# An LSTM with residual on one core: the cell from i*g to h computed in two halves of 64 columns

## The diff under test

The elementwise work from i*g to hT_hi (ig, c, the transpose to cT, tanh, the scaled hT_hi) is issued in two halves, columns 0 to 63 and 64 to 127, each with a semaphore increment of its own. The semaphores of these operations count two per step. In the first product of the h part, TensorE waits for the first half before block kc = 0 and for the second before kc = 2. f*c, the transpose to oT, hT, hT_lo and the output are made whole as before. In the first 7 steps ScalarE and VectorE use halves up to tanhcT, and hT is made whole.

```diff
--- before.py
+++ after.py
@@ -33,6 +33,7 @@
     NXA = NA // XM
     PIECE = 1024
     NP = KC * W // PIECE
+    halves = [slice(0, HS // 2), slice(HS // 2, HS)]
     TINY = 2.0 ** -48
     EXPONENT = 0x7F800000
 
@@ -176,8 +177,11 @@
                 product(u, x_lo, w_hi[0], u * XC, False)
 
             def h_part(t, u):
-                pe.wait_ge(hi_ready, t - N32 + 1)
-                product(u, hT_hi, w_hi[1], 0, False)
+                for kc in range(KC):
+                    if kc % 2 == 0:
+
+                        pe.wait_ge(hi_ready, 2 * (t - N32) + kc // 2 + 1)
+                    product_kc(u, hT_hi, w_hi[1], 0, kc, False)
                 product(u, hT_hi, w_lo[1], 0, False)
                 pe.wait_ge(lo_ready, t - N32 + 1)
                 product(u, hT_lo, w_hi[1], 0, True).then_inc(z_done, 1)
@@ -243,8 +247,9 @@
                 nc.scalar.activation(g[:, :], z[u][:, 3 * HS:4 * HS], ACT.Tanh, scale=unscale).then_inc(g_ready, 1)
                 nc.scalar.activation(ifo[:, 2 * HS:3 * HS], z[u][:, 2 * HS:3 * HS], ACT.Sigmoid,
                                      scale=unscale).then_inc(o_ready, 1)
-                act.wait_ge(cT_ready, t + 1)
-                nc.scalar.activation(tanhcT[:, :], cT[:, :], ACT.Tanh).then_inc(tanhc_ready, 1)
+                for k, s in enumerate(halves):
+                    act.wait_ge(cT_ready, 2 * t + k + 1)
+                    nc.scalar.activation(tanhcT[:, s], cT[:, s], ACT.Tanh).then_inc(tanhc_ready, 1)
 
             def seed(u, scale):
                 nc.scalar.activation(z[u][:, :], bias_raw[:, :], ACT.Copy, scale=scale).then_inc(seeded, 1)
@@ -369,16 +374,18 @@
                 dve.wait_ge(if_ready, t + 1)
                 nc.vector.tensor_tensor(c[:, :], ifo[:, HS:2 * HS], c[:, :], ALU.mult).then_inc(fc_ready, 1)
                 dve.wait_ge(g_ready, t + 1)
-                nc.vector.tensor_tensor(ig[:, :], ifo[:, 0:HS], g[:, :], ALU.mult).then_inc(ig_ready, 1)
+                for s in halves:
+                    nc.vector.tensor_tensor(ig[:, s], ifo[:, s], g[:, s], ALU.mult).then_inc(ig_ready, 1)
                 dve.wait_ge(fc_ready, t + 1)
-                dve.wait_ge(ig_ready, t + 1)
-                nc.vector.tensor_tensor(c[:, :], c[:, :], ig[:, :], ALU.add).then_inc(c_ready, 1)
-                dve.wait_ge(c_ready, t + 1)
-                nc.vector.transpose(cT[:, :], c[:, :]).then_inc(cT_ready, 1)
+                for k, s in enumerate(halves):
+                    dve.wait_ge(ig_ready, 2 * t + k + 1)
+                    nc.vector.tensor_tensor(c[:, s], c[:, s], ig[:, s], ALU.add).then_inc(c_ready, 1)
+                for k, s in enumerate(halves):
+                    dve.wait_ge(c_ready, 2 * t + k + 1)
+                    nc.vector.transpose(cT[:, s], c[:, s]).then_inc(cT_ready, 1)
                 dve.wait_ge(o_ready, t + 1)
                 nc.vector.transpose(oT[:, :], ifo[:, 2 * HS:3 * HS]).then_inc(oT_ready, 1)
                 dve.wait_ge(oT_ready, t + 1)
-                dve.wait_ge(tanhc_ready, t + 1)
 
             def output(t, it, u, unscale):
                 if u % C == 0 and not (isinstance(it, int) and it == 0 and u < YS):
@@ -389,14 +396,17 @@
                                                op1=ALU.add).then_inc(y_ready, 1)
 
             def plain_h(t):
+                dve.wait_ge(tanhc_ready, 2 * t + 2)
                 nc.vector.tensor_tensor(hT[:, :], tanhcT[:, :], oT[:, :], ALU.mult).then_inc(hT_ready, 1)
 
             def scaled_h(t, r):
-                nc.vector.scalar_tensor_tensor(out=hT_hi[:, :], in0=tanhcT[:, :], scalar=h_scale[r], in1=oT[:, :],
-                                               op0=ALU.mult, op1=ALU.mult).then_inc(hi_ready, 1)
+                for k, s in enumerate(halves):
+                    dve.wait_ge(tanhc_ready, 2 * t + k + 1)
+                    nc.vector.scalar_tensor_tensor(out=hT_hi[:, s], in0=tanhcT[:, s], scalar=h_scale[r],
+                                                   in1=oT[:, s], op0=ALU.mult, op1=ALU.mult).then_inc(hi_ready, 1)
                 nc.vector.scalar_tensor_tensor(out=hT[:, :], in0=tanhcT[:, :], scalar=h_scale[r], in1=oT[:, :],
                                                op0=ALU.mult, op1=ALU.mult).then_inc(hT_ready, 1)
-                dve.wait_ge(hi_ready, t - N32 + 2)
+                dve.wait_ge(hi_ready, 2 * (t - N32 + 2))
                 dve.wait_ge(hT_ready, t + 1)
                 nc.vector.tensor_tensor(hT_lo[:, :], hT[:, :], hT_hi[:, :], ALU.subtract).then_inc(lo_ready, 1)
```

## What the kernel has to compute

```python
def step(carry, xz_t):
    prev_h, prev_c = carry
    z = xz_t + prev_h @ Wh            # xz = x @ Wx + b, Wh is 512 x 2048
    ai, af, ao, ag = jnp.split(z, 4, axis=1)
    i = jax.nn.sigmoid(ai)
    f = jax.nn.sigmoid(af)
    o = jax.nn.sigmoid(ao)
    g = jnp.tanh(ag)
    next_c = f * prev_c + i * g
    next_h = o * jnp.tanh(next_c)
    return ((next_h, next_c), next_h)
_, hs = jax.lax.scan(step, (h0, c0), jnp.swapaxes(xz, 0, 1))
return x + jnp.swapaxes(hs, 0, 1)
```

## The kernel as it stood

| | |
|---|---|
| time, median of 3 runs (lowest to highest) | 732.22 us (730.92 to 733.24) |
| time of the profiled execution | 732.81 us |
| span of the profile | 731.0 us |
| TensorE matmuls (PE) busy | 707.0 us, 97% |
| VectorE (DVE) busy | 398.1 us, 54% |
| ScalarE (ACT) busy | 241.6 us, 33% |
| chain that ended last | PE 92%, DVE 4%, ACT 2%, DMA 1%, issue 1% |
| mean granted clock of TensorE | 0.984 of full speed |

### Profiler output for the unedited kernel

The page is one execution under the profiler, slowest core; times in us unless marked ns, Lnnn a source line. Parts: engine busy times, 40 slices in busy tenths (PEclk is TensorE's granted clock), DMA queues, the critical chain, the costliest instruction groups (busy, mean ns, idle before and its releaser), DMA issues.

```text
span 731.0 us, 27799 instructions
## 1 busy us (share of the span) xinstructions
PE 707.0 (97%) x12096; PEld 318.2 (44%) x12096; DVE 398.1 (54%) x1324; ACT 241.6 (33%) x690; POOL 1.6 (0%) x8
## 2 busy tenths in 40 slices
PE   6999999999999999999999999999999999999964
PEld 1333444444444444444444444444444444444421
DVE  4787546555455555545555555554545555455533
ACT  3556753233232323323233332323323233332211
POOL 0000000000000000000000000000000000000000
PEclk8999999999999999999999999999999999999987
DMA  9950000000000000000000000000000000000000
GB/s 334 412 202 16 10 17 17 17 10 17 17 8 14 14 7 14 14 14 7 14 14 7 14 14 14 7 14 14 7 14 14 14 8 14 14 7 14 17 9 14
DMA packets 13043, 26.02 MB, mean 36 GB/s; under 512 B 1488, under 2 KB 9808, under 8 KB 11984
## 3 DMA queue, kind: packets, MB, share of 16 engines
q1 hardware_dynamic: 12816, 25.24, 9.3%
q10 hardware_dynamic: 192, 0.26, 0.1%
HBM read 17.10 MB, written 8.39 MB: 35 GB/s over the span
## 4 chain that ended last, share of the span: by engine, by line
PE 92%; DVE 4%; ACT 2%; DMA 1%; issue 1%; ACTq 0%; DVEq 0%
PE z L161 92%; DMA bias_raw<-in_bias 1%; ACT ifo L241 1%; DVE hT_hi L395 1%; DVE cT L377 1%; ACT tanhcT L247 1%; DVE c L375 1%; DVE c L370 1%; DVE ig L372 0%; ACTq L235 0%; ACT z L250 0%; DVEq L381 0%; DVEq L374 0%; DVE hT_lo L401 0%; DVE hT L397 0%
## 5 line engine op out<-in xcount | busy, mean ns | idle before, releaser
L370 DVE TENSOR_TENSOR c<-ifo,c 128x128 f32<-128x128 f32 x128 | 37.3, 292 | 252.7 <-ACT ifo L241 252.7
L241 ACT ACTIVATE ifo<-z 128x256 f32<-128x256 f32 x128 | 49.2, 384 | 344.7 <-PE z L161 344.7
L161 PE MATMUL z<-wh_hi,hT_hi 128*32 128x512 f16 x1936 | 127.0, 382 | 11.4 <-DVE hT_hi L395 10.5
L161 PE MATMUL z<-wh_hi,hT_lo 128*32 128x512 f16 x1936 | 128.7, 387 | 0.0
L161 PE MATMUL z<-wh_lo,hT_hi 128*32 128x512 f16 x1936 | 128.7, 387 | 0.0
L161 PE MATMUL z<-wx_hi,x_hi 128*32 128x512 f16 x1936 | 125.5, 379 | 0.0
L161 PE MATMUL z<-wx_lo,x_hi 128*32 128x512 f16 x1936 | 125.5, 379 | 0.0
L161 PE MATMUL z<-wx_hi,x_lo 128*32 128x512 f16 x1936 | 125.5, 379 | 0.0
L161 PEld LDWEIGHTS z<-wh_hi,hT_hi 128*32 128x32 f16 x1936 | 40.6, 96 | 95.5 <-DVE hT_hi L395 68.7
L250 ACT ACTIVATE z<-bias_raw,scl 128x512 f32<-128x512 f32 x121 | 81.2, 672 | 0.5 <-DVE scl L356 0.5
L247 ACT ACTIVATE tanhcT<-cT 128x128 f32<-128x128 f32 x128 | 39.9, 312 | 125.0 <-DVE cT L377 125.0
(11 more groups left out here) (48 smaller groups left out, 351.6 us busy)
## 6 DMA issues: line engine op xcount, KB each, us to landing
x_all<-in_xT SPq DMA_DIRECT2D x16, 512.0 KB, 18.1
out_y<-y SPq DMA_DIRECT2D x64, 128.0 KB, 1.7
wx<-in_wx SPq DMA_DIRECT2D x4, 1024.0 KB, 11.2
wh<-in_wh SPq DMA_DIRECT2D x4, 1024.0 KB, 19.0
bias_raw<-in_bias ACTq DMA_DIRECT2D x4, 64.0 KB, 6.4
hT<-in_h0T SPq DMA_DIRECT2D x1, 64.0 KB, 13.4
```

What stands on the lines that cost most here:

```text
L161: mm = pe.matmul(z[u][j * B:(j + 1) * B, :], stationary[:, cols + kc * B:cols + (kc + 1) * B], moving[:, kc * W + j * G:kc * W + (j + 1) * ...
L241: nc.scalar.activation(ifo[:, 0:2 * HS], z[u][:, 0:2 * HS], ACT.Sigmoid, scale=unscale).then_inc(if_ready, 1)
L370: nc.vector.tensor_tensor(c[:, :], ifo[:, HS:2 * HS], c[:, :], ALU.mult).then_inc(fc_ready, 1)
```

## On the chip

The kernel now needs 2.9% less time.

| | before | after |
|---|---|---|
| time, median (lowest to highest) | 732.08 us, 4 runs (730.92 to 733.24) | 710.57 us, 4 runs (709.87 to 712.36) |
| ratio after to before, 95% interval | | 0.971 (0.9685 to 0.9735) |
| time of the profiled execution | 732.81 us | 710.01 us |
| span of the profile | 731.0 us | 708.2 us |

The change makes the kernel 21.5 us faster, 2.9%. The forecast was 716 us, range 712 to 729.

A forecast was written before the change was run, and what follows sets the result against it. TensorE was taken to bound the kernel, lacking work for 0.14 us of each 5.34 us step; 121 split steps at 0.13 to 0.14 us save 16 to 17 us from 732.08 us, giving 716 us, range 712 to 729.

The forecast's parts named there:

- Bound by TensorE, with a gap that the late h leaves: Each step: TensorE works on six products and lacks work for 0.14 us of 5.34 us because hT_hi comes late.
- The cost of a half: VectorE and ScalarE operations from ig to hT_hi: a half of 64 columns should be about 65 ns shorter.
- More chain gain than gap, so the gap closes: Chain from ig to weight load: 0.25 us gained against a 0.14 us gap, so the gap closes nearly whole.
- The 0.05 us that was taken off: Taken from the chain's 0.3 us gain for first halves behind second halves on VectorE and the later oT transpose.
- the 0.43 us at which it was wanted: Second half of hT_hi: estimated 0.14 us behind the first, wanted by TensorE only 0.43 us after it, half a product.
- the sum: Over the 121 split steps, 0.13 to 0.14 us gained in each, 16 to 17 us in all.
- the rival that was named: Halves keep nearly whole operation cost; added waits and later oT delay hT_hi 0.1 us more: about 744 us; slower 0.08.

## Afterwards

### Why the prediction was right or wrong

**What the change did.** The main cause of the 21.5 us (732.08 to 710.57 us, ratio 0.971, interval 0.9685 to 0.9735) is that the chain from i*g to the first weight load with the new h became 0.36 us shorter (1.88 to 1.52 us), of which TensorE had been missing 0.15 us in each step. The step fell from 5.33 to 5.18 us, which is six products of 0.863 us without a gap; 116 steps x 0.153 us are 17.7 us. Two runs bracket it: with hT_hi alone in halves, the load came 0.06 us earlier and the step was 5.27 us (722.94 us in all); with an idle operation that delayed the load of the changed kernel by 0.28 us, the step was 5.26 us (724.05 us).

**Bound by TensorE, with a gap that the late h leaves: right.** The prediction read the gap from two starts in the timeline (last x product at 410.48, next h product at 411.49, 1.01 us where a product takes 0.87). After the change these starts are 0.86 us apart.

**The cost of a half: right, a little low.** It was put at 65 ns less for 64 columns, from 484 ns at 256 and 352 ns at 128 columns. Measured: c from 292 to 220 ns, tanh from 312 to 248 ns, hT_hi from 352 to 282 ns, and the transpose to cT from 311 to 221 ns, the most of all. The Trainium skill, page "VectorE: DVE Perf Modes", section "The TRN2 errata — SBUF-src ops pay a fixed extra latency per instruction", gives (N + 151) / 0.96 ns for an fp32 tensor_tensor add of N columns, which it found exact at 512 and 2048. As an estimate by that page this is 291 ns for 128 columns and 224 ns for 64; this trace agrees within 2%, with 292 and 220 ns for c.

**More chain gain than gap, so the gap closes: right, and wider than said.** The gain from ig to the load was forecast at 0.25 us and is 0.36 us: the largest part is ig to c, 0.27 us from start to start in place of 0.39, of which the shorter operation explains only 0.06; why the rest of the wait shrank was not tried. The 0.05 us that was taken off for first halves standing behind second halves does not show. The second half of hT_hi came 0.20 us behind the first, not 0.14, and still well before the 0.43 us at which it was wanted. What there is to spare was also more than the difference between gain and gap, since a weight load may come 0.20 us later than it usually does before its matmul is late. With TensorE made to wait for the whole of hT_hi, which brings the load 0.18 us later, the kernel took 711.53 us, and with an idle VectorE operation of 64 columns ahead of hT_hi, which brings it 0.08 us later, 711.24 us, both with 5.18 us a step in the loop. So the part of the change that lets TensorE start on half of h is worth little here: the halves on VectorE and ScalarE had already brought the load early enough.

**The step that failed: the sum.** It said 121 steps x 0.13 to 0.14 us, 16 to 17 us; the runs gave 21.5 us, and 710.57 us lies below the range, which ended at 712. The terms, by the traces:
- The gap of a step is 0.153 us, not 0.135: 5.333 - 5.180, over 116 steps 17.7 us. The prediction measured a product, 0.866 us, in a stretch that begins with a product that had waited. The next product in the trace of the kernel before starts 0.88 us after the 406.15 of the first:

```profile
407.03 1.04 PE L161 MATMUL z<-wh_lo,hT_hi 128*32 128x512 f16 x16
```

  From there to 410.48 it is four intervals of 0.863 us, products that did not wait. Three nanoseconds in a product are 0.02 us in a step and 2 us in the kernel.
- Left out: in the kernel before, one step in each turn of the loop of eight took 5.43 us or a little more, and one 5.68 us; with two steps of 5.40 and 5.42 us ahead of the loop that is 1.6 us in all. The one step of 5.34 us that was read is of the usual kind.
- Left out: in the last four steps TensorE has no x part to hide the chain, which was 0.32 us shorter in each (2.51 to 2.19 us from the gates to the load). By the kernel before and a second trace of the changed kernel the end gave 1.3 us in all, and not 4 x 0.135. The first trace gave 3.35 us there, 2 us of them by h parts that ran at a higher granted clock. The chain does not always count whole at the end: with the last five cells whole again it was 0.54 us longer than in the changed kernel, and the h parts then took 4.11 to 4.23 us in place of 4.43 to 4.52 (one of each: granted clock 0.67 against 0.62).

Together 20.6 us, which is also what the two traces give from the first to the last hT_lo (653.44 us before, 632.78 us in the second trace of the changed kernel); the terms were read from these traces, so this shows only that nothing of their difference is left over. The remaining 0.9 us of the 21.5 is not assigned to a cause.

**The range was too narrow on the fast side.** Its low end, 712 us, is 20 us below the kernel before, only 3 us beyond the largest gain that the sum gave, and what was left out adds 2.4 us by itself (1.6 us, and 1.3 us at the end in place of 4 x 0.135). A lengthening, the rival that was named (halves keep their fixed cost, about 744 us), had no support: a half does keep about 0.15 of its 0.22 us (292 ns at 128 columns less 2 x 72 ns), but the two halves of an operation start only 0.13 to 0.20 us apart and overlap.

### What to carry to other kernels

Where an engine waits once a step for a chain of small dependent operations, measure two distances: how late the chain is, and how much earlier than necessary its result could be taken. A shorter chain pays one for one until the first is gone and then nothing, so cutting an elementwise chain in two halves is worth at most the gap; here it won the whole gap, and letting TensorE start on a half added next to nothing. For the sum take the length of a step from the whole stretch (first to last step, divided by their number), add the steps that differ from it, and count steps without filler work by themselves, since nothing hides the chain there. Read the granted clock in those steps too: here h parts at a higher clock were worth 2 us in one trace, and made up for most of a longer chain in another.

### What the runs showed of the hardware

- In this kernel the weight load leads its matmul by 0.21 us while products follow one another without a gap, and that lead is a buffer. With 0.03 us of it left the matmul was still in time; beyond it the step grows as the load is later, 0.28 us of delay costing 0.08 us.
- The granted clock at the end can be worth several us of this kernel. Windows of the first trace of the change (us, then busy time of PE, PEld, DVE, ACT and POOL, granted clock, DMA share, GB/s):

```profile
675.00:680.00 5.00, 3.08 (x60) 1.43 (x48) 2.49 (x14) 1.10 (x5) 0.00 (x0) 1.00 0.00 0
680.00:685.00 5.00, 4.35 (x48) 1.50 (x48) 1.36 (x5) 0.31 (x3) 0.00 (x0) 0.66 0.08 28
685.00:690.00 5.00, 3.10 (x44) 1.40 (x48) 2.66 (x13) 0.83 (x5) 0.00 (x0) 0.82 0.01 3
```

The first product behind the first wait without an x part, in the same trace:

```profile
680.32 1.05 PE L162 MATMUL z<-wh_hi,hT_hi 128*32 128x512 f16 x16 [2.24 <-DVE hT_hi L405]
```

TensorE had idled for 2.24 us, and the granted clock fell from 1.00 to a mean of 0.66, a mixture of 2.4 and 1.2 GHz. When it falls differs: with TensorE made to wait for all of hT_hi it had idled for 2.66 us at this place, and the clock was still 1.00 through the h part behind, which took 2.83 us. At the lower level a product of 16 matmuls took 1.71 us (687.78 to 689.49 in a second trace of the changed kernel, granted clock 0.50), at the upper 0.863 us. By column strip, four matmuls each, that is 427 and 216 ns. The Trainium skill, page "TensorE: Matmul & The Clock Gate", section "Wait — 56ns, not 53.3ns?", states 426.7 and 215.7 ns from start to start for 512 columns at the two levels. The traces agree with it. With the idle operation of 64 columns added, one of the four executions had a mean granted clock of 1.0 and took 705.15 us, where the other three, at 0.984 to 0.988, took 710.60 to 712.56 us.
- The same whole-tile operations, with the same shapes, took 2.51 us from the gates to the load in the kernel before and 2.73 us in the kernel whose last five cells were whole again. A chain's waits depend on more than its operations, and here on what was not found out.
